# Column-tiled products in a short self attention, and listed work orders in three long attentions

**Trace summary.** One profiled execution on the slowest core, in us unless ns is written; L12 is line 12 of the kernel. 1 busy time (PEld: TensorE's weight loads), 2 busy tenths in 40 slices (PEclk: granted clock), 3 DMA queues, 4 the chain that ended last, 5 costly groups with the idle time before them and its releaser, 6 DMA issues.

```text
span 1057.0 us, 24684 instructions
## 1 busy us (share of the span) xinstructions
PE 920.5 (87%) x9363; PEld 595.3 (56%) x9363; DVE 575.2 (54%) x1265; ACT 509.2 (48%) x754; POOL 362.3 (34%) x481
## 2 busy tenths in 40 slices
PE   5758999999787897978999999988698899999977
PEld 3435666666554444943666666654494466666653
DVE  7566566667232564135666666615313666666725
ACT  5555666665412114212666666531413366666541
POOL 6654555561000115046655554010312333333000
PEclk9688999999999996666999999999858799999999
DMA  9752443337327204316334333110413544443200
GB/s 261 174 146 60 118 119 103 106 88 244 120 75 205 59 0 124 84 39 160 102 105 111 106 110 88 27 59 1 126 43 95 132 118 118 117 116 88 61 1 9
DMA packets 76824, 106.27 MB, mean 101 GB/s; under 512 B 9370, under 2 KB 70426, under 8 KB 76480
## 3 DMA queue, kind: packets, MB, share of 16 engines
q1 hardware_dynamic: 75152, 102.26, 34.9%
q10 hardware_dynamic: 1584, 2.79, 0.9%
HBM read 41.17 MB, written 0.23 MB: 39 GB/s over the span
## 4 chain that ended last, share of the span: by engine, by line
PE 58%; DVE 15%; issue 14%; ACT 6%; POOL 3%; DMA 2%; SPq 1%; ACTq 0%; POOLq 0%; DVEq 0%
PE oacc_ps L579 10%; PE ring_ps L553 9%; PE score_ps L567 7%; PE ring_ps L537 6%; DVE max_sb L686 6%; PE ring_ps L530 6%; PE oacc_ps L895 4%; PE ring_ps L1173 3%; PE oacc_ps L334 2%; PE ring_ps L543 2%; PE ring_ps L522 2%; ACT key_sb L641 1%; POOL hat_sb L755 1%; DMA prob_sb<-ctx_T 1%; DMA nat_sb<-ctx_nat 1%
## 5 line engine op out<-in xcount | busy, mean ns | idle before, releaser
L686 DVE TENSOR_REDUCE max_sb<-ring_ps 128x1 f32<-128x500 f32 x576 | 356.3, 672 | 175.8 <-PE ring_ps L553 175.8
L659 ACT ACTIVATE prob_sb<-score_ps 125x896 f32<-125x896 f32 x288 | 257.2, 919 | 133.1 <-PE score_ps L567 132.2
L553 PE MATMUL ring_ps<-kstack,qstack 128*128 128x500 bf16 x576 | 204.4, 393 | 24.7 <-DVE max_sb L686 16.8
L764 POOL TENSOR_TENSOR key_sb<-key_sb,part_sb 128x500 f32<-128x500 f32 x72 | 81.9, 1137 | 282.8 <-ACT key_sb L641 282.8
L567 PEld LDWEIGHTS score_ps<-qstack,kstack 128*128 128x128 bf16 (+1 forms) x2304 | 145.4, 102 | 48.8 <-issue 8.1
L567 PE MATMUL score_ps<-qstack,kstack 128*128 128x112 bf16 (+3 forms) x2304 | 167.5, 214 | 2.5 <-ACT qstack L663 2.3
L579 PE MATMUL oacc_ps<-prob_sb,val_sb 125*32 125x168 f32 (+1 forms) x3456 | 140.2, 295 | 12.7 <-ACT prob_sb L659 12.3
L579 PEld LDWEIGHTS oacc_ps<-prob_sb,val_sb 125*32 125x32 f32 x3456 | 98.1, 110 | 51.9 <-ACT prob_sb L659 23.6
L553 PEld LDWEIGHTS ring_ps<-kstack,qstack 128*128 128x128 bf16 (+1 forms) x576 | 52.6, 98 | 111.1 <-issue 59.8
L755 POOL TENSOR_SCALAR hat_sb<-nat_sb,norm_now 125x128 f32<-125x128 f32 x192 | 87.6, 471 | 5.0 <-POOL norm_now L745 5.0
L771 POOL TENSOR_TENSOR part_sb<-key_sb,part_sb 128x500 bf16<-128x500 f32 x72 | 81.7, 1134 | 5.8
(11 more groups left out here) (208 smaller groups left out, 1038.0 us busy)
## 6 DMA issues: line engine op xcount, KB each, us to landing
kstack<-part_sb SPq DMA_DIRECT2D x432, 125.0 KB, 2.4
nat_sb<-ctx_nat SPq DMA_DIRECT2D x22, 672.0 KB
nat_sb<-ctx_T SPq DMA_DIRECT2D x8, 750.0 KB, 4.4
qstack<-qpart_sb SPq DMA_DIRECT2D x24, 224.0 KB, 3.6
w_sb<-ctx_nat SPq DMA_DIRECT2D x5, 672.0 KB
w_sb<-weights SPq DMA_DIRECT2D x1, 3076.5 KB, 12.7
prob_sb<-ctx_T SPq DMA_DIRECT2D x4, 750.0 KB, 7.3
tok<-ctx_nat SPq DMA_DIRECT2D x3, 672.0 KB
```

The lines of the kernel that those rows point to most:

```text
L553: last = pe.matmul(ps[:, 0:KB], queries(p, n, D), kstack[:, u, p, j * KB:(j + 1) * KB], start=True, stop=True)
L659: ins = act.activation(dst, score_ps[0:CK, c % 2, :, 0:HALF], ACT.Exp)
L686: ins = dve.tensor_reduce(max_sb[:, p, j:j + 1], ring_ps[:, self.bank[name], 0:KB], AX.X, ALU.max)
L764: ins = pool.tensor_tensor(rest, rest, part_sb[:, 0, cols], ALU.subtract)
```

**Starting point.**

| what | before |
|---|---|
| time, median of 3 (lowest to highest) | 1056.95 us (1056.18 to 1058.56) |
| time of the profiled execution | 1058.8 us |
| its span | 1057.0 us |
| TensorE busy | 920.5 us (87%) |
| VectorE / ScalarE / GpSimd busy | 575.2 / 509.2 / 362.3 us |
| share of TensorE in the chain of waits | 58% |
| mean granted TensorE clock | 0.914 |

**Reference program.**

```python
qkv = x_norm @ W_qkv + b_qkv            # self attention, 16 heads of 8 features, 56 x 56 scores
attn_w = softmax(einsum('bhqd,bhkd->bhqk', q, k) * scale)
attn_out = einsum('bhqk,bhkd->bqhd', attn_w, v).reshape(B, N, H) @ W_proj + b_proj
x = x + gate_a[:, None] * attn_out
...
kv_c = _ln(context) @ W_kvc + b_kvc     # long attention, 1500 keys (L3: no _ln here)
c_attn_out = softmax(q_c k_c * scale) v_c
x = x + c_attn_out @ W_cproj + b_cproj
```

**Modification.** In `Own`, the values become the stationary operand (32 columns a head, of which the head's own are the first eight) and the probabilities the moving one (56 columns). Four heads' products go to four column tiles of 32, in turn. The sums come from four further products a batch, of 224 columns, with 32 columns of ones. VectorE takes one reciprocal and one product of 128 x 224 a batch. There is no transpose: the result is in the layout that the projection reads, with 32 rows a head, and the projection's weights are padded with zero rows to four blocks; its products run per pair of batches, inside the loop. The bias of the values is added by two products where the values are made. In `Heads`, the orders of TensorE and ScalarE are written out; they hold the same steps as before.

```diff
-                    beside = {0: mm[0:2], 1: ["OT", *T3, mm[2]], 2: ["OTT", "K0"], 3: mm[3:5], 4: ["K1", *mm[5:7]],
-                              5: mm[7:10], 6: mm[10:12], 7: ["K2", *mm[12:14]], 8: mm[14:17], 9: mm[17:19],
-                              10: mm[19:22], 11: mm[22:24]}
+                    pe = ("M0.0 OT S0 M0.1 T0 S1 T1 S2 M0.2 T2 K0 M0.3 S3 M0.4 PV0 M0.5 M0.6 K1 S4 M0.7 M1.0 S5 "
+                          "PV1 M1.1 M1.2 S6 K2 M1.3 M1.4 PV2 M1.5 S7 OTT M1.6 S8 M1.7 M2.0 PV3 M2.1 S9 M2.2 V0 "
+                          "M2.3 M2.4 S10 S11 M2.5 M2.6 PV4 M2.7 V1 PV5 MTa MTb V2 ").split()
+                    act = ("E0 T0 T1 E1 T2 k0.0 K0 E2 E3 k0.1 K1 E4 E5 E6 k0.2 K2 E7 E8 E9 V0 E10 E11 V1 shift1 "
+                           "V2 ").split()
                 else:
-                    beside = {0: mm[0:1], 1: ["K0", "OT", mm[1]], 2: ["OTT", mm[2]], 3: ["K1", *mm[3:5]], 4: mm[5:7],
-                              5: ["K2", *mm[7:9]], 6: mm[9:12], 7: mm[12:14], 8: mm[14:17], 9: mm[17:19],
-                              10: mm[19:22], 11: mm[22:24]}
-                pe = []
-                for c in range(NC):
-
-                    more = beside.get(c, [])
-                    pe += [f"S{c}", *more[:-1]] + ([f"PV{c // 2 - 1}"] if c and c % 2 == 0 else []) + more[-1:]
-                pe += ["V0", f"PV{NPV - 1}", "V1", "MTa", "MTb", "V2"]
-
-                act = []
-                for c in range(NC):
-                    act += [f"E{c}", *(T3 if c == 1 else [])]
-                    for j in J:
-                        if f"K{j}" in beside.get(c, []):
-                            act += [f"k0.{j}", f"K{j}"]
-                act += ["V0", "V1", "shift1", "V2"]
+                    pe = ("S0 M0.0 K0 M0.1 S1 S2 K1 M0.2 OT S3 K2 M0.3 M0.4 PV0 M0.5 S4 M0.6 S5 M0.7 M1.0 PV1 "
+                          "OTT M1.1 S6 M1.2 M1.3 PV2 M1.4 M1.5 S7 M1.6 S8 M1.7 M2.0 S9 V0 M2.1 M2.2 PV3 M2.3 "
+                          "M2.4 S10 S11 M2.5 M2.6 PV4 M2.7 V1 PV5 MTa MTb V2 ").split()
+                    act = ("E0 k0.0 K0 E1 k0.1 K1 E2 k0.2 E3 K2 E4 E5 E6 E7 E8 V0 E9 E10 E11 V1 shift1 V2 ").split()
 
...
+                self.banks = [oacc_ps[:, :], ring_ps[:, 1, :]]
+
+            def outputs(self, n, part):
+
+                cols = OWN_ROWS * LQ
+                return self.banks[n % 2][:, part * cols:(part + 1) * cols].rearrange("p (a q) -> p a q", q=LQ)
+
+            def tensor(self, pe, x_ready, meanwhile, meanwhile_read, project):
                 s = self.s
                 for b in range(B):
                     last = pe.matmul(score_ps[0:LQ, 0, b // 4, (b % 4) * D:(b % 4 + 1) * D], by_batch(xh_t)[:, b, :],
-                                     self.wval, start=True, stop=True)
+                                     self.wval, start=(b % 4 == 0), stop=False, skip_group_check=True)
+                for i in range(2):
+                    last = pe.matmul(score_ps[0:LQ, 0, i, :].rearrange("p (b k) -> p b k", b=4),
+                                     self.bval.broadcast_to([D, LQ]),
+                                     ident[:, :].unsqueeze(1).broadcast_to([D, 4, D]), start=False, stop=True,
+                                     skip_group_check=True)
                 last.then_inc(s["values_made"], 1)
                 x_ready(pe)
                 meanwhile(0)
...
                                          queries(p, n), start=True, stop=True)
                     last.then_inc(s["scores"], 1)
 
-                def pair(i, more):
-                    pe.wait_ge(s["normed"], i + 1)
-                    for r in range(2):
-                        pe.wait_ge(s["probs"], 2 * i + r + 1)
-                        for h in range(NH):
-                            last = pe.matmul(oacc_ps[0:LQ, (r * NH + h) * OW:(r * NH + h + 1) * OW],
-                                             prob_sb[0:LQ, r, h * LQ:(h + 1) * LQ], own_val[:, 2 * i + r, h, :],
-                                             start=True, stop=True)
-                        last.then_inc(s["attended"], 1)
-                    if more:
-                        for r in range(2):
-
-                            scores(2 * i + 2 + r, r)
-                    pe.wait_ge(s["normed"], i + 2)
-                    pe.wait_ge(s["finished"], i + 1)
-                    for r in range(2):
-                        last = pe.transpose(ring_ps[:, 1, r * LQ:(r + 1) * LQ], own_out[:, r, :], ident[0:LQ, 0:LQ])
-                    last.then_inc(s["turned"], 1)
+                def attend(n):
+
+                    r = n % 2
+                    if n >= 2:
+                        pe.wait_ge(s["finished"], n - 1)
+                    pe.wait_ge(s["probs"], n + 1)
+                    probs = prob_sb[0:LQ, r, :].rearrange("p (a t q) -> p a t q", t=4, q=LQ)
+                    for a in range(OWN_ROWS):
+                        for t in range(4):
+                            at = n * D + (4 * a + t) * HD
+                            pe.matmul(self.outputs(n, 0)[t * GW:(t + 1) * GW, a, :], own_val[:, at:at + GW],
+                                      probs[:, a, t, :], start=True, stop=True, skip_group_check=True)
+                    for t in range(4):
+                        last = pe.matmul(self.outputs(n, 1)[t * GW:(t + 1) * GW, :, :], own_val[:, B * D:B * D + GW],
+                                         probs[:, :, t, :], start=True, stop=True, skip_group_check=True)
+                    last.then_inc(s["attended"], 1)
 
                 pe.wait_ge(s["shifts_in"], 1)
                 meanwhile(2)
...
                 pe.wait_ge(s["shifts_placed"], 16)
                 for r in range(2):
                     scores(r, r)
-                for i in range(B // 2):
-                    pair(i, i < B // 2 - 1)
+                for n in range(B):
+                    attend(n)
+                    if n + 2 < B:
+                        scores(n + 2, n % 2)
+                    if n >= 3 and n % 2:
+                        pe.wait_ge(s["finished"], n - 1)
+                        project(pe, (n - 3) // 2)
+                pe.wait_ge(s["finished"], B)
+                project(pe, B // 2 - 1)
 
...
-                with act.Fori(0, B // 2) as i:
-                    for r in range(2):
-                        act.wait_ge(s["scores"], 2 * i + r + 1)
-                        act.wait_ge(s["attended"], 2 * i + r + 1)
-                        act.activation(prob_sb[0:LQ, r, :].rearrange("p (h q) -> p h q", h=2),
-                                       score_ps[0:LQ, r, :, 0:HALF], ACT.Exp).then_inc(s["probs"], 1)
+                for n in range(B):
+                    act.wait_ge(s["scores"], n + 1)
+                    if n >= 2:
+                        act.wait_ge(s["attended"], n - 1)
+                    act.activation(prob_sb[0:LQ, n % 2, :].rearrange("p (h q) -> p h q", h=2),
+                                   score_ps[0:LQ, n % 2, :, 0:HALF], ACT.Exp).then_inc(s["probs"], 1)
 
...
-                with dve.Fori(0, B // 2) as i:
-                    dve.wait_ge(s["attended"], 2 * i + 4)
-                    ps = oacc_ps[0:LQ, 0:2 * NH * OW].rearrange("q (r h k) -> q r h k", r=2, k=OW)
-                    dve.reciprocal(own_rec[:, :, :], ps[:, :, :, HD]).then_inc(s["sums"], 1)
-                    dve.wait_ge(s["sums"], i + 1)
-                    dve.tensor_tensor(own_out[:, :, :].rearrange("q r (h k) -> q r h k", k=HD), ps[:, :, :, 0:HD],
-                                      own_rec[:, :, :].unsqueeze(3).broadcast_to([LQ, 2, NH, HD]),
-                                      ALU.mult).then_inc(s["normed"], 1)
-                    dve.wait_ge(s["turned"], i + 1)
-                    dve.tensor_scalar(o_t[:, bass.ds(i * 2 * LQ, 2 * LQ)], ring_ps[:, 1, 0:2 * LQ], self.bval, None,
-                                      ALU.add).then_inc(s["finished"], 1)
+                sums = T(6)[:, 0:OWN_ROWS * LQ].rearrange("p (a q) -> p a q", q=LQ)
+                for n in range(B):
+                    dve.wait_ge(s["attended"], n + 1)
+                    if n:
+                        dve.wait_ge(s["finished"], n)
+                    dve.reciprocal(sums, self.outputs(n, 1)).then_inc(s["sums"], 1)
+                    dve.wait_ge(s["sums"], n + 1)
+                    dve.tensor_tensor(own_o[:, :, n * LQ:(n + 1) * LQ], self.outputs(n, 0), sums, ALU.mult)\
+                        .then_inc(s["finished"], 1)
 
...
+        def project(l):
+
+            def product(pe, i):
+                cols = slice(2 * i * LQ, 2 * (i + 1) * LQ)
+                for a in range(OWN_ROWS):
+                    last = pe.matmul(d_mid[l].ps("proj")[:, cols], w(NAMES[l]["proj"], a), own_o[:, a, cols],
+                                     start=(a == 0), stop=(a == OWN_ROWS - 1))
+                if i == B // 2 - 1:
+                    d_mid[l].pe.done(last, "proj")
+            return product
+
...
-                keep_busy(pe, 2)
-                pe.wait_ge(*last_output(att_own[l]))
```

(47 more changed lines are left out.)

**Predicted.** The prediction took TensorE to bound both the long and the self attentions. 18 us from two self attentions plus about 7 us from the long attentions' orders made 25 us: 1032 us, range 1018 to 1049 us.

**Effect.** Run time went down by 6.1%.

| what | before | after |
|---|---|---|
| time, median | 1056.97 us (1056.18 to 1058.56) | 991.34 us (990.64 to 996.08) |
| ratio of times, 95% interval | | 0.9387 (0.9355 to 0.9418) |
| span of the profiled execution | 1057.0 us | 989.1 us |
| TensorE busy | 920.5 us (87%) | 868.6 us (88%) |
| VectorE busy | 575.2 us | 606.3 us |

The change took 65.6 us off, where 25 were forecast. The stretch of the self attentions answers to the earlier trace rows. First the windows view of the kernel after (stretch, us, busy us of TensorE, its weight loads, VectorE, ScalarE, GpSimd with instructions, clock, DMA share, GB/s): both self attentions, from the first scores to the end of the projection.

The account below looks back on a forecast made before the run.

Parts of the forecast that it names:

- a new order can win back only its 1.0 us of idle and some pipeline drain: Long attention: TensorE busy 26.50 of 27.48 us a period at clock 1.00, so reordering could recover little more than idle time.
- 0.3 us a period, 7 us in all: Long attentions: expected gain from the new orders, 0.3 us a period over 24 periods, about 7 us.
- Single maxima remove waits such as the 0.17 us between two maxima: Long attentions: placing maxima singly removes TensorE's waits on VectorE, such as one of 0.17 us.
- M0.0 and OT ahead of S0 cover the wait: Long attentions, head of period: these steps cover the wait that makes S0 last 1.03 us instead of 0.56.
- The self attention, 18 us forecast: Two self attentions: long moving operands and no transposes save 9 us each, after 1 us off for the value bias.
- the clock would stay up: Self attentions: the 18 us saving assumed the TensorE clock stays up as in the long attention; before, its mean was 0.56.
- as forecast (21.5): Self attention: eight batches at 2.1 us make 17 us, plus 3 us projection and 1.5 us tail, about 21.5 us.
- VectorE's reciprocal and product (under 1 us) hide: Self attention: VectorE's work on a batch, under 1 us, hides behind TensorE's 2.1 us a batch.
- 29.8 + 1.5 us: Self attention: time of stage and projection in the kernel before, against which the new 21.5 us was set.
- the 1 us for the bias: Self attention: 1 us taken off the forecast saving for the value bias, leaving 9 us in each.
- The slower side: Self attentions: clock falls anyway, a batch costs some 4.4 us, each 4 us more than before; about 1068 us; slower 0.11.

**Why the prediction was wrong.**

Forecast were 1032 us (1018 to 1049), 25 us less. Measured were 991.34 us, 65.6 us less. The direction was right and the time lies far outside the range.

**The main cause.** The listed orders of the long attentions gave 42.6 of the 65.6 us: with the new self attention alone the kernel took 1033.98 us, with both parts 991.34 us. (In the traces of these two some 3.5 us of the difference is a lower clock in one self attention.) In steady periods (one batch each; the mean of four, from transposes of the maxima to the next ones) the lists took off 2.87 us of 27.60 in the second long attention and 1.88 of 26.27 in the third. Two things in them are shown. First, the place of the maxima: with these put back among the score groups as they had stood, all else as listed, a period grew by 1.14 us (1.40 us in the third attention). This was waiting of TensorE for VectorE to read one of three PSUM banks: with half the work per maximum (VectorE reads 250 of 500 columns) the old period fell by 1.1 to 1.2 us, and the new period not at all (24.70 against 24.73 us). Second, in the two attentions that normalise the context, the head of the period, where now a product for maxima and the turning of the output stand ahead of the first score group (S0): with the old head alone put back a period grew by 1.0 to 1.1 us. With the value products put back behind the last maximum a period grew by 0.2 to 0.4 us, at no change in the kernel's time. In the second attention these add to 2.45 of 2.87 us, though they need not add exactly. The rest, 0.4 us, was not isolated; the trace of before has a wait of the second key product on ScalarE's reading of the first (0.30 us at 591.24) that the trace of after does not show at 578.42, which is argued and not tested.

**The step that failed: "a new order can win back only its 1.0 us of idle and some pipeline drain".** The prediction read 26.50 us of busy time in a period of 27.48 us as a floor, and took 0.3 us a period, 7 us in all. The drain was named and not sized. The records of the products for maxima are 0.37 to 0.39 us long where the products start 0.21 us apart, so a wait behind one hides some 0.17 us of itself under its record, and a shorter one vanishes. Behind S0's slow start no wait shows either, only products that start further apart. After the change TensorE was busy 24.57 us with the same work. The Trainium skill, page Perfetto Trace Analysis, section "Identifying the Most-Contended Engine", says that the matmul busy share is no good measure of how near a kernel is to its bound. The trace agrees: 1.93 us of "busy" went away with no instruction removed. The section's reason is that pipelined instructions look smaller in the trace; here the records of these products are longer than the distance between their starts, and the measurement decides. A nearer floor is the sum of the undisturbed distances from start to start; it was not worked out for a whole period.

**The mechanisms named for the lists** were right and far undersized. "Single maxima remove waits such as the 0.17 us between two maxima": that line shows 0.17 us on TensorE for a loss of about 0.3 us, and there are several in a period (six on the weight loads' line, 2.0 us in all). "M0.0 and OT ahead of S0 cover the wait": forecast at 1.03 against 0.56 us, at most 0.5 us; the old head put back cost 1.0 to 1.1 us a period. The loss went on behind S0's line: the next product started 1.15 us after S0, where the listed head needs 0.56 us. The two single lines alone (0.17 and 0.47 us) add to about 0.6 us a period, and the prediction then wrote 0.3 us; the 1.0 us of idle was its ceiling.

**The self attention, 18 us forecast, 24.2 us measured.** That the clock would stay up was right for the profiled execution of the kernel after (0.58 before, 0.90 and 0.88 after, over the whole stretch), but it does not always: in four of twelve traced stretches with the new self attention the clock fell midway, to a mean of 0.65 to 0.66, and the stretch took 25.1 to 25.4 us. With the clock up, the stage with its projection took 21.6 us, as forecast (21.5), but for another reason. "VectorE's reciprocal and product (under 1 us) hide" was wrong: the reciprocal of 128 x 224 takes 1.56 us and the product 0.39 us, and they set 2.09 us a batch, while TensorE needs 0.90 us for the products where 1.6 us was forecast. Two errors cancelled, which was luck. What lay beyond the forecast is in the side it was measured from: from the first scores to the end of the projection the kernel before took 33.15 us, not the 29.8 + 1.5 us that were put against it, and the 1 us for the bias did not show. With the new self attention alone, the whole stretch from the last transposes of the first long attention to the first of the second fell by 12.1 us (228.7 to 216.6), more than the 11.6 us. The stretch from the second to the third fell by only 8.1 us (148.2 to 140.1), as the clock fell in that self attention. Another 2.8 us of this trace's 22.9 us lie where nothing was changed, ahead of the first transposes and in the periods, and have no cause shown.

**The slower side.** A clock that falls in the self attention did come, in four of twelve traced stretches, but not at the price named. That was 4.4 us a batch and 4 us more than before for each self attention. At the lower level two batches with a projection took 6.82 us, 3.4 us a batch, and the whole stretch took 25.1 us where the old one took 33.3: it costs some 3.5 us of the gain and does not turn it. The waits added by the lists outweighed what they removed only in the last interval of the first two attentions (23.12 against 21.50 us).

**What to carry to other kernels.**

Do not take TensorE's busy time for its floor: sum the distances between starts where nothing disturbs it, and read waits from the weight loads' lines as well as from the matmuls'. An engine that is busy 64% of a period can still set the pace of its middle. Spread what it has to read over the whole period, and test it by halving its work before and after: here halving gained 1.1 us a period in the old order, about what the place of the maxima was worth (1.14 us), and nothing in the new one. Look at the distance to the next product behind a wait as well, and put steps that need not wait between the wait and a group of short products. The third long attention still has its waiting group first, and loses there what the other two no longer lose; that was not tried. Where a broadcast of a sum is computed by matmul to avoid a transpose, price the reciprocal on the broadcast shape first.

**What the runs showed of the hardware.**

- A reciprocal of 128 x 224 fp32 from PSUM took 1.56 us, four times the 0.39 us of a product of that shape. The Trainium skill, page VectorE: DVE Perf Modes, section "First, the fixed hardware budget", says that the reciprocal is an iterated division in the pipe, repeated eight times; the runs here show only the durations.
- Thirty-two column-tiled fp32 instructions of 56 columns start within 0.41 us (414.90 to 415.31), 13 ns apart, where the 24 of a `PV` step, most of 168 columns, take 0.97 us in the long attention.
- Eight score products behind a wait take 1.0 to 1.2 us where they take 0.56 us in a stream that runs: TensorE's sequencer handed them out 0.11 us apart, each behind an address instruction, where the others start 0.05 us apart. Two other steps between the wait and them brought them back to 0.57 us.
- With the same instructions in the self attention, the granted clock over the stretch was 0.88 to 0.95 in eight traced stretches and 0.65 to 0.66 in four; the four took some 3.5 us longer (25.1 against 21.6 us).
